# The last attention stage of a five-stage graph network kernel: a new slot plan, and the multiplication and copy work of its softmax given to other engines

## What was changed

Only the last stage behaves differently. VectorE now multiplies both halves of the exponentials by the inverse sums, right after it has made them and one slot earlier; ScalarE copies both halves of the turned probabilities; GpSimd does neither. The exponentials come in three pieces where there were four. The input of the next quad is turned in evenly spaced slots, its normalisation statistics are taken one quad further ahead (with a ring of six quads of input in place of four, and loads issued ahead of stores), the output projection stands one slot earlier, and the projection pieces are dealt in other shares.

```diff
--- before.py
+++ after.py
@@ -63,13 +63,14 @@
 ATTENTION_PLAN = dict(
     scores=[0, 4, 8, 12], weigh=[0, 4, 8, 12], max=[1, 5, 9, 13], exp=[3, 7, 11, 15], exp_pieces=3,
     turn=[6, 10, 14, 18], pt=[6, 10, 14, 18], values=[8, 12, 16, 20], o=[9, 13, 17, 21],
-    h=[9, 11, 13, 15], h_lo=[10, 12, 14, 16], stats=[2, 2, 3, 3], eps=4, apply=[6, 7, 8, 9])
+    h=[9, 11, 13, 15], h_lo=[10, 12, 14, 16], ahead=0, stats=[2, 2, 3, 3], eps=4, rstd=4, apply=[6, 7, 8, 9])
 LAYER0_PLAN = dict(ATTENTION_PLAN, halve=[6, 10, 14, 18], invert=[10, 14, 18, 22], turn_back=[10, 14, 18, 22],
                    divide=[11, 15, 19, 23], add=[12, 16, 20, 24], bias=7, load=[13, 24, 9, 29])
-LAYER3_PLAN = dict(ATTENTION_PLAN, exp=[2, 6, 10, 14], exp_pieces=4, halve=[1, 5, 9, 13], halve_on=[3, 7, 11, 15],
-                   invert=[6, 10, 14, 18], scale=[6, 10, 14, 18], turn=[7, 11, 15, 19], pt=[7, 11, 15, 19],
-                   values=[9, 13, 17, 21], o=[10, 14, 18, 22], out=[14, 18, 22, 26], y=[15, 19, 23, 27],
-                   load=[15, 15, 9, 10])
+LAYER3_PLAN = dict(ATTENTION_PLAN, exp=[2, 6, 10, 14], halve=[1, 5, 9, 13], halve_on=[3, 7, 11, 15],
+                   invert=[5, 9, 13, 17], rstd=15, turn=[7, 11, 15, 19], pt=[7, 11, 15, 19],
+                   values=[9, 13, 17, 21], o=[10, 14, 18, 22], out=[13, 17, 21, 25], y=[14, 18, 22, 26],
+                   h=[3, 7, 11, 15], h_lo=[4, 8, 12, 16], ahead=1, stats=[3, 7, 11, 13], eps=14, apply=[1, 5, 9, 13],
+                   load=[15, 2, 24, 7])
 
 
 def due_in(n, slots):
@@ -504,7 +505,8 @@
     masked = beta is not None
     TILES = 3 + 3 + G
     PIECES = TILES * C
-    ph = Phase(nc, ctx, name, quads, consts, x_in, x_out, adj, weights, m0, first, 3 if masked else 4)
+    ph = Phase(nc, ctx, name, quads, consts, x_in, x_out, adj, weights, m0, first, 3 if masked else 4,
+               ring_quads=RING if masked else RING + 2)
     ph.TILES = TILES
     sb, ps, sem, real = ph.sb, ph.ps, ph.sem, ph.real
     PLAN = LAYER0_PLAN if masked else LAYER3_PLAN
@@ -582,6 +584,10 @@
 
         return max(g + 1 - G * (out // SLOTS) - (G if out % SLOTS >= slot else 0) for g, out in enumerate(PLAN["out"]))
 
+    def normed(j):
+
+        return j + 1 + PLAN["ahead"]
+
     def turns_before(q, g):
 
         slot = PLAN["out"][g]
@@ -621,8 +627,12 @@
                     if due(G * (j - 1)):
                         sp.wait_ge(scores_taken, G * (j - 1))
                 sp.dma_start(ph.adj[par][:], quad_of(adj, j)).then_inc(ph.adj_landed[par], 16)
-            ph.store_x(sp, j - 2, par)
-            ph.load_x(sp, j + 2, par)
+            if PLAN["ahead"]:
+                ph.load_x(sp, j + 2, par)
+                ph.store_x(sp, j - 2, par)
+            else:
+                ph.store_x(sp, j - 2, par)
+                ph.load_x(sp, j + 2, par)
             ph.load_next(sp, j)
 
         pipeline(nc, sp, quads, iteration)
@@ -809,7 +819,7 @@
                     for back, g in due_in(n, [slot + p for slot in PLAN["exp"]]):
                         exponentials(j - 1 - back, g, p)
                 for back, g in due_in(n, PLAN["pt"]):
-                    for k in range(2 if masked else 1):
+                    for k in range(2):
                         take_probs(j - 1 - back, g, k)
                 if not masked:
                     for back, g in due_in(n, PLAN["o"]):
@@ -867,15 +877,6 @@
                 if due(G * (j - 1)):
                     dve.wait_ge(pv_done, G * (j - 1))
             nc.vector.tensor_tensor(v[par][:, g, :], ph.ps_proj[t % 2][:, 0:D], bv_rows[:], ALU.add).then_inc(v_taken, 1)
-
-        def take_probs(q, g, k):
-            if not real(q):
-                return
-            e = G * q + g
-            dve.wait_ge(pt_turned[k], e + 1)
-            if due(e - 1):
-                dve.wait_ge(pv_done, e - 1)
-            nc.vector.tensor_copy(half(pt[g % 2], k), half(square, k)).then_inc(pt_taken[k], 1)
 
         def invert_sums(q, g):
 
@@ -904,8 +905,9 @@
             if not real(q):
                 return
             dve.wait_ge(rc_ready, G * q + g + 1)
-            probs = half(sc[g % 2], 0)
-            nc.vector.tensor_tensor(probs, probs, over(half(rc, 0), P, 3), ALU.mult).then_inc(scaled[0], 1)
+            for k in range(2):
+                probs = half(sc[g % 2], k)
+                nc.vector.tensor_tensor(probs, probs, over(half(rc, k), P, 3), ALU.mult).then_inc(scaled[k], 1)
 
         def take_turned(q, g):
 
@@ -964,6 +966,10 @@
         def iteration(j, par):
             if isinstance(j, int) and j == 0:
                 prepare()
+            if PLAN["ahead"] and isinstance(j, int) and j == -1:
+                for g in range(G):
+                    ph.norm_stats(dve, 0, 0, g)
+                ph.norm_eps(dve, 0)
             for n in range(SLOTS):
                 ph.first_lo(dve, j, n)
                 ph.next_lo(dve, j, n)
@@ -980,24 +986,22 @@
                     for back, g in due_in(n, PLAN["divide"]):
                         divide_rows(j - 1 - back, g)
                 else:
-                    for back, g in due_in(n, PLAN["pt"]):
-                        take_probs(j - 1 - back, g, 1)
                     for back, g in due_in(n, PLAN["y"]):
                         take_y(j - 1 - back, g)
                 for back, g in due_in(n, PLAN["invert"]):
                     invert_sums(j - 1 - back, g)
+                    if not masked:
+                        scale_probs(j - 1 - back, g)
                 if not masked:
-                    for back, g in due_in(n, PLAN["scale"]):
-                        scale_probs(j - 1 - back, g)
                     for back, g in due_in(n, PLAN["o"]):
                         take_o_lo(j - 1 - back, g)
                 for t in TAKE[n]:
                     if t >= 2 * C:
                         take_v(j, par, t - 2 * C)
                 for _, g in due_in(n, PLAN["stats"]):
-                    ph.norm_stats(dve, j + 1, 1 - par, g)
+                    ph.norm_stats(dve, normed(j), normed(par) % 2, g)
                 if n == PLAN["eps"]:
-                    ph.norm_eps(dve, j + 1)
+                    ph.norm_eps(dve, normed(j))
                 if masked and n == PLAN["bias"]:
                     make_bias(j, par)
 
@@ -1026,13 +1030,6 @@
                     pool.wait_ge(folded, FOLDS * e + k)
                 nc.gpsimd.tensor_tensor(out, wide[:, :, :, 0:n], wide[:, :, :, n:2 * n], ALU.add).then_inc(folded, 1)
 
-        def scale_probs(q, g):
-            if not real(q):
-                return
-            pool.wait_ge(rc_ready, G * q + g + 1)
-            probs = half(sc[g % 2], 1)
-            nc.gpsimd.tensor_tensor(probs, probs, over(half(rc, 1), P, 3), ALU.mult).then_inc(scaled[1], 1)
-
         def add_rows(q, g):
             if not real(q):
                 return
@@ -1046,17 +1043,17 @@
             if not masked and isinstance(j, int) and j == 0:
                 pool.wait_ge(ph.rows_in, 32)
                 pool.wait_ge(ph.x_landed[0], 16)
+            if PLAN["ahead"] and isinstance(j, int) and j == -1:
+                ph.norm_rstd(pool, 0)
             for n in range(SLOTS):
-                if n == PLAN["eps"]:
-                    ph.norm_rstd(pool, j + 1)
+                if n == PLAN["rstd"]:
+                    ph.norm_rstd(pool, normed(j))
                 for back, g in due_in(n, PLAN["halve"]):
                     halve(j - 1 - back, g, range(FOLDS if masked else 1))
                 if masked:
                     for back, g in due_in(n, PLAN["add"]):
                         add_rows(j - 1 - back, g)
                 else:
-                    for back, g in due_in(n, PLAN["scale"]):
-                        scale_probs(j - 1 - back, g)
                     for back, g in due_in(n, PLAN["halve_on"]):
                         halve(j - 1 - back, g, range(1, FOLDS))
                     if real(j) and n in (0, 4, 8, 12):
```

## The program it belongs to

```python
def _L3_gnn_ref(x, encoding_bias, Wq, Wk, Wv, bv, Wo, bo):
    q = (x @ Wq.T).reshape(B, N, 12, 32)
    k = (x @ Wk.T).reshape(B, N, 12, 32)
    v = (x @ Wv.T + bv).reshape(B, N, 12, 32)
    a = jnp.einsum('bnhd,bmhd->bhnm', q, k) * SCALE + encoding_bias[:, None, :, :]
    pad_mask = jnp.all(a == 0, axis=-1)
    a = jnp.where(pad_mask[..., None], -jnp.inf, a)
    a = jax.nn.softmax(a, axis=-1)
    a = jnp.nan_to_num(a)
    o = jnp.einsum('bhnm,bmhd->bnhd', a, v).reshape(B, N, 384)
    return o @ Wo.T + bo

...
h = jnp.maximum(_layernorm(x, axis=-1), 0.0)
x = x + _L3_gnn_ref(h, adj, L3_gnn_Wq, L3_gnn_Wk, L3_gnn_Wv, L3_gnn_bv, L3_gnn_Wo, L3_gnn_bo)
```

## Where the time went without the edit

| what | value |
| --- | --- |
| median time of 3 runs | 2893.28 us |
| the profiled execution: time, span | 2891.34 us, 2889.6 us |
| granted TensorE clock, mean | 0.968 of full speed |
| busy: TensorE, VectorE, ScalarE, GpSimd | 2611.2, 2162.0, 1577.3, 1516.6 us |
| VectorE in the last stage: bias add (L853), row maxima (L859), low part of the turned input (L453) | 1753, 1749, 558 ns each |
| ScalarE in the last stage: high part of the turned input (L445) | 488 ns each |

### One profiled run, no edit

The page is one execution under the profiler, slowest core; times in us unless marked ns, Lnnn a source line. Parts: engine busy times, 40 slices in busy tenths (PEclk is TensorE's granted clock), DMA queues, the critical chain, the costliest instruction groups (busy, mean ns, idle before and its releaser), DMA issues. The chain is left out here.

```text
span 2889.6 us, 61662 instructions
## 1 busy us (share of the span) xinstructions
PE 2611.2 (90%) x19392; PEld 2248.1 (78%) x19392; DVE 2162.0 (75%) x4930; ACT 1577.3 (55%) x4413; POOL 1516.6 (52%) x1789
## 2 busy tenths in 40 slices
PE   7999999879999987999994999999588888888896
PEld 6888888758888866999884988888467677776675
DVE  5888878757888874777776688787657777777776
ACT  5888887744455442445443334344256666666665
POOL 2666666733344340545544245444446666666665
PEclk9999999979999988999997999999789999999999
DMA  2111111121221213232232121212110101010100
GB/s 94 52 51 51 51 51 51 54 90 42 75 76 51 82 46 107 73 109 85 97 126 97 36 76 51 76 51 67 56 59 27 51 25 51 25 51 25 51 17 34
DMA packets 146992, 176.14 MB, mean 61 GB/s; under 512 B 5825, under 2 KB 146881, under 8 KB 146881
## 3 DMA queue, kind: packets, MB, share of 16 engines
q1 hardware_dynamic: 146880, 174.74, 18.4%
HBM read 111.81 MB, written 62.91 MB: 60 GB/s over the span
## 5 line engine op out<-in xcount | busy, mean ns | idle before, releaser
L779 ACT ACTIVATE l_sc<-l_sc,l_nm 128x128 f32<-128x128 f32 x1536 | 536.3, 392 | 47.3 <-POOL l_fold L1027 41.1
L477 PE MATMUL l_ps_proj<-w_hi,l_hT_hi 128*128 128x384 f32 x960 | 365.6, 381 | 10.6 <-DVE l_lin L1830 8.0
L1027 POOL TENSOR_TENSOR l_fold<-l_fold 128x384 f32<-128x384 f32 (+4 forms) x704 | 344.9, 490 | 51.6 <-issue 1.4
L1027 POOL TENSOR_TENSOR l_fold<-l_sc 128x768 f32<-128x768 f32 x128 | 236.2, 1845 | 209.0 <-DVE l_rc L888 110.3
L479 PE MATMUL l_ps_proj<-w_hi,l_hT_lo 128*128 128x384 f32 x960 | 324.2, 338 | 0.0
L478 PE MATMUL l_ps_proj<-w_lo,l_hT_hi 128*128 128x384 f32 x960 | 324.1, 338 | 0.0
L686 PE MATMUL l_ps_r<-ident,l_sc 128*128 128x128 f32 x1536 | 208.5, 282 | 74.6 <-DVE l_sc L908 36.5
L686 PEld LDWEIGHTS l_ps_r<-ident,l_sc 128*128 128x128 f32 x1536 | 174.6, 144 | 107.4 <-issue 53.2
L468 PE MATMUL l_ps_proj<-l_hT_hi,w_hi 128*128 128x512 f32 x576 | 248.5, 431 | 9.7 <-DVE l_hT_lo L453 7.6
L470 PE MATMUL l_ps_proj<-l_hT_hi,w_lo 128*128 128x512 f32 x576 | 228.9, 397 | 0.0
L469 PE MATMUL l_ps_proj<-l_hT_lo,w_hi 128*128 128x512 f32 x576 | 227.9, 396 | 0.0
(11 more groups left out here) (282 smaller groups left out, 7850.8 us busy)
## 6 DMA issues: line engine op xcount, KB each, us to landing
l_x<-mid SPq DMA_DIRECT2D x32, 768.0 KB, 4.6
mid<-l_x SPq DMA_DIRECT2D x30, 768.0 KB, 3.9
l_x<-in_x_dram SPq DMA_DIRECT2D x16, 768.0 KB, 4.7
l_adj<-in_adj_dram SPq DMA_DIRECT2D x48, 256.0 KB, 4.5
l1a_x<-mid SPq DMA_DIRECT2D x16, 768.0 KB, 7.0
l1b_x<-mid SPq DMA_DIRECT2D x16, 768.0 KB, 6.7
h_mid<-l1a_cs SPq DMA_DIRECT2D x15, 768.0 KB, 4.6
mid<-l1b_x SPq DMA_DIRECT2D x15, 768.0 KB, 7.9
```

The lines of the kernel that those rows point to most:

```text
L477: mm(out, hi, self.w_hi[m][:, c, :], start=(c == 0), stop=False)
L779: last = nc.scalar.activation(sc[g % 2][:, i, c, :], sc[g % 2][:, i, c, :], ACT.Exp, bias=nm[g % 2][:, i, c:c + 1], **row_sum)
L1027: nc.gpsimd.tensor_tensor(out, wide[:, :, :, 0:n], wide[:, :, :, n:2 * n], ALU.add).then_inc(folded, 1)
```

## Expected

The prediction took TensorE to set the last stage's pace, about 10.3 us work and 1.45 us idle per graph. Saving 64 x 0.8 = 51 us and losing 5 at the start gave 2893 - 51 + 5 = 2847 us, range 2822 to 2885.

## On the chip

The kernel now needs 0.81% less time.

The changed kernel took 2868.79 us (median of 4 runs, 2867.16 to 2871.1), the kernel before 2893.02 us. The ratio is 0.9919 with a 95% interval of 0.9902 to 0.9937, so 24.2 us were gained. In the two traces the last stage, from its first input load to the end, shrank from 2889.6 - 2091.13 = 798.5 us to 2867.1 - 2094.66 = 772.4 us, which is 26.0 us; the change does not touch the other stages.

The account below looks back on a forecast made before the run.

Parts of the forecast that it names:

- TensorE's idle time as the thing to be gained: Last stage: TensorE sets the pace, with 1.45 us idle per 11.73 us graph, nearly all before three steps.
- Eight tenths of a us gained per graph: Last stage: some 0.8 of 1.45 us idle goes, to about 10.95 us a graph, 51 us over 64 graphs.
- The strongest rival, a VectorE loop that is too long: Last stage: VectorE's in-order loop may exceed 11.8 us, ending 10 to 20 us slower, near 2910 us; slower given 0.09.
- The start: Start of last stage: second quad's statistics now stand ahead of the first quad's work, costing some us, put at 5.

## Afterwards

### Why the prediction was right in its direction and too large in its gain

**The main cause.** The new plan alone (old shares of the engines) took 2829.2 us against 2892.2 us before: it gains 63.0 us. Moving the work between the engines gives 39 us of that back, so the whole change gains 24.2 us. Put in one after the other, the steps are: the plan, -63.0 us; GpSimd's half of the multiplication to VectorE, +31.4 us (2860.6 us); VectorE's half of the copy to ScalarE, +8.2 us (2868.8 us). The last step is small: the intervals of the two ratios touch, though no execution of the one kernel took as long as any of the other.

**TensorE's idle time as the thing to be gained: right.** The prediction counted 1.45 us of idle time in each graph of 11.73 us, before the turning of the probabilities, the output projection and the turning of the input. The last two went from 13.6 and 10.0 us in a stretch of 400 us to 0.0, in the whole change and with the plan alone. With the plan alone graphs came about 10.75 us apart inside the stage, and TensorE was busy 381 of 400 us. Which part of the plan did this (the even slots of the input's turning, the earlier output projection, the shares of the projection pieces, the statistics one quad ahead, the exponentials in three pieces) was not tried separately.

**Eight tenths of a us gained per graph: too much, and this is the step that failed.** It was 0.51 us: from 11.73 to 11.22 us a graph. The 0.8 us were not added up from terms. The prediction took the exchange of work as neutral for VectorE ("gains 0.96 us and loses 0.96 us"), as harmless for ScalarE because ScalarE was busy only 257 of 400 us, and as a gain for the path, because VectorE's two multiplications end 1.92 us after the inverse and GpSimd's one 2.24 us. The runs showed three things in its place:

- The two operations stand in different places. In the new order the multiplication lies between the row maxima and the moments, and the copy that VectorE gave up lay behind the moments. With both multiplications and the copy on VectorE, the engine was busy 376 of 400 us and the kernel took 31.4 us more than with GpSimd's half left to it. GpSimd's 2.24 us had cost TensorE 7.4 us of waiting in 400. Part of VectorE's load is stretching beside GpSimd's folds, not work; how much of the 31.4 us that is was not tried.
- ScalarE was idle over a quarter of the time, but only while it waited for exponentials to become possible. From the first exponential to the high part of the next input it then runs almost without a gap. The second copy stands in that run, ahead of the next scores; TensorE's wait for ScalarE's copies before the scores is 20.6 us in 400 in the changed kernel and 5.4 us with the plan alone.
- GpSimd, relieved, did not help. Without its multiplication it runs into a wait of 5.4 us for VectorE's moments, once in four graphs, with six folds queued behind it. That one graph takes 13.4 to 13.7 us, the others 11.12, 10.37 and 10.19. With five of these folds left out it takes 11.8 us, the others are unchanged, and the kernel takes 2840.4 us, 28 us less. The wait alone does not do it: with the copy given back to VectorE it is as long (5.46 us), and the long graph takes only 11.8 to 12.1 us. It takes the late folds and ScalarE's second copy together.

**The strongest rival, a VectorE loop that is too long: it was there, and smaller than feared.** The prediction gave it 2910 us if the loop passed 11.8 us. VectorE's load did become the limit in some graphs (it is idle for only 0.4 us in the one of 10.19 us), but the plan had more to give than the loop took. On the old plan the same move of work costs only 4 us (2896.1 us against 2892.2), and these hold a slower clock: the mean granted clock of that kernel is 0.956 to 0.961, against 0.965 to 0.970, for an estimated 15 to 18 us. What the move takes back is thus a matter of the new order and not of the move alone.

**The start: about right.** It was put at 5 us. The first multiplication comes 6.1 us later after the stage's first load than before.

**What was not foreseen: VectorE and GpSimd stretch each other.** The multiplication averaged 1248 ns instead of 958, and GpSimd's folds of 384 elements 1207 ns instead of 997. The trace of before already had a sign of it: one of VectorE's operations on 12 elements (L892) takes 1.77 us at 2474.93 us and 0.17 us in most graphs. This looked like the main cause, and it was not: with the folds held back until VectorE had multiplied, the average fell to 1046 ns and the time did not fall (2872.6 us, some 11 us of it, by estimate, a clock that fell more often). The graphs with a full clock were as long as before. It costs only where VectorE is on the path. With GpSimd's power step put behind the folds, so that they ran early and beside the multiplication, the long graph fell from 13.5 to 12.0 us, but the graph ahead of it rose from 10.19 to 11.15 us, and of 28 us to be had only 8 came.

### What to carry to other kernels

An exchange of equal work between engines is not neutral when the two pieces stand in different places of in-order streams. Ask for each piece what lies just behind it and whether the engine is idle at that place, not how idle it is on average. Where one change holds a new order and a new division of work, cost them apart: here the order was worth 63 us and the division took back 39. And a wait that comes once in several rounds is found in the distances of single rounds; averages and busy shares do not show it. Before two kernels' times are compared, their granted clocks should be: one experiment here lost an estimated 15 to 18 us to the clock, which would otherwise be put down to the work that was moved.

### What the runs showed of the hardware

VectorE and GpSimd block each other when a VectorE operation has both inputs in SBUF and GpSimd's reads SBUF too. In the changed kernel's timeline above, the inverse product on 12 elements a partition (L901) starts at 2497.00 us and ends at 2498.58 us. It takes 170 ns at its fastest; here it ended with GpSimd's fold (2496.70 + 1.84 = 2498.54 us). In the other direction, GpSimd's next fold, from 768 to 384 elements, takes 1.81 us at 2498.62 us, where VectorE's multiplication had started 0.01 us before it; in the kernel before such a fold took 997 ns on average. The bias addition of 1536 elements, with one input in PSUM, took between 1745 and 1760 ns in all 64 cases, beside GpSimd or not. The Trainium skill says the same in "SBUF — State Buffer", section "SBUF: two separate sides": the port pair that VectorE shares with GpSimd is an exclusive lock, held for the whole instruction by the one that starts first, and a VectorE operation with two SBUF inputs needs it when GpSimd's operation reads SBUF. The trace agrees, with the 1.58 us above.

What this lock costs is decided by the order of the work. Most of the stretching, with VectorE's multiplication at 1248 ns on average, fell into graphs in which ScalarE's run or GpSimd's late fold set the pace, and taking a good part of it away gained no time.

TensorE's clock fell behind waits of a little over 2 us. With both multiplications on VectorE under the old plan, TensorE stood still for 2.1 to 2.2 us once in four graphs, and with each of these restarts from 2240 us on the granted clock was 0.50 for 3.4 us. The kernel before waits at most 1.5 us at once in the same stretch and keeps 1.00. One such fall costs about 1.5 us: with GpSimd's folds held back the same graph takes 12.65 us with it and 11.12 us without. The wait alone does not tell: in that kernel one of 2.2 us came once in four graphs, and the clock fell every second time; and the kernel before has one such fall at 2191 us, behind waits of 1.4 and 0.5 us.
